# Attention scores kept in HBM by image row, then by tap, instead of by tap, then by pixel

## The chip, the cores and the metric

The kernel runs on one core of a Trainium2 chip, as one program. The metric is the device time of one execution in microseconds (us). A core has TensorE (PE, matmuls), VectorE (DVE), ScalarE (ACT) and GpSimd (POOL) for arithmetic, and sixteen DMA engines that move data between HBM and the on-chip memory SBUF. DMAs are issued here by SyncE (SP), which does no arithmetic, and by ACT; "SPq" and "ACTq" in a row are the instructions with which they do so.

## What is computed

A Mamba block (selective scan) on four 32x32 images of 96 channels comes first; the change leaves it alone. A convolutional attention block follows, and in it this part is at stake (six heads, 16 channels a head, a 7x7 window, so 49 taps):

```python
qk = concatenate([q * scale, k], axis=1)                   # 24 pictures (4 images x 6 heads), 32 channels
attn = conv7x7(qk, dm_w) + dm_b                            # 24 x 49 taps x 32 x 32
attn = softmax(attn.reshape(4, 6, 49, 32, 32) + rel_bias, axis=2)     # over the 49 taps
out = einsum("bnckhw,bnkhw->bnchw", patches7x7(v), attn)   # each pixel: 49 shifted values, weighted
x1 = shortcut + proj(out);  result = x1 + c2(gelu(c1(x1)))
```

## The kernel before

The function `attention` works through the 24 pictures (image and head) in two shapes. As PE makes the scores, a **pair** p (0 to 11) is two pictures and is made in two halves th (0 and 1) of 16 image rows each. In a half, a picture's scores stand on 49 partitions, one for each tap, with 512 pixels (16 rows of 32) along a partition. As softmax and weighting want them, a **tile** j (0 to 5) is four pictures, that is pairs 2j and 2j + 1, with image rows on the 128 partitions (four pictures of 32 rows) and 49 taps of 32 pixels along a partition. Taps have to change places with image rows in between, and this is done through a tensor in HBM, `scores_d`.

- **PE** (`score`, L1172 to L1188) makes a half with 28 taps for each of two pictures, waiting only for its input `x4` and for the bank of `sc_ps` to be free. After pairs 1, 4 and 7 it makes the q, k and v of the next image (`qkv`, L1158): four matmuls in two banks, so that the third waits until ACT has emptied the bank of the first (`left_act`).
- **ACT** (`store_scores`, L1271) copies a finished half from `sc_ps` to `sc` with a bias (L1278), and at once issues two DMAs that store it in `scores_d`, one for each picture (L1282). Behind these in its queue stand, after pairs 1, 4 and 7, the copies of q, k and v (L1252 to L1262), and at six places the exponentials of a tile, `exps(j)` (L1292): tile 0 and 3 behind the copies of pairs 1 and 7, tiles 1, 2 and 4 right behind the stores of the first half of pairs 4, 6 and 10, tile 5 in the MLP.
- **SP** (`load_scores`, L1062) waits for the two stores of a half (`sc_stored`) and then issues two loads into `at` (L1071), 16 partitions each. In the same queue, in an order written out by hand (L1101 to L1134), stand the loads of PE's next inputs (`put_x4`, L1015), the stores of v (L1059), the loads of the value windows `vw` (L1085), the stores of a finished tile's output `o_d` (L1092) and the loads `o` of it for the projection (L1099).
- **DVE** waits for all eight loads of a tile (`maximum`, L1422), takes the maximum over taps (L1426) and subtracts it in two steps (L1431), first the taps of POOL. It then weights 4 of the 7 window rows (L1338 to L1457).
- **POOL** weights the other 3 window rows of a tile (L1338 to L1355, 14 instructions), after ACT's first exponential of that tile (L1295). At the end of a tile DVE adds the two parts and normalises (L1480 to L1487), and the output goes out and comes back by DMA for the projection and the MLP of an image on PE, ACT and DVE.

Of the kernel before, what the change touches and what calls it, by code (L numbers as in the profile page):

```python
# [7 lines left out]
F32 = mybir.dt.float32  # L8
# [5 lines left out]
B, C, H, W = 4, 96, 32, 32  # L14
L = H * W
HALF = L // 2
# [15 lines left out]
K2 = WIN * WIN  # L32
R = WIN // 2
HP = H + 2 * R
IMAGES = B * HEADS
# [21 lines left out]
def cols(th, n=HALF):  # L57
    return slice(th * n, (th + 1) * n)
# [847 lines left out]
def attention(nc, t, x1, early, bn_stats, scratch):  # L906

    scores_d, v_d, o_d = scratch
    with ExitStack() as ctx:
        def sb(name, shape, dt=F32):  # L910
            return ctx.enter_context(nc.sbuf_tensor(name, shape, dt))
# [27 lines left out]
        sc = sb("sc", [128, 2, L])  # L939
# [45 lines left out]
        def pv_before(j):  # L985
            return sum(5 * n + 2 for n in DVE_ROWS[:j])
# [7 lines left out]
        def pp_before(j):  # L994
            return sum(5 * (WIN - n) - 1 for n in DVE_ROWS[:j])
# [35 lines left out]
        def left(eng, name):  # L1031

            mine = [n for n in JOB if by_dve(n) == by_dve(name)]
            eng.wait_ge(left_dve if by_dve(name) else left_act, mine.index(name) + 1)

        @block.sync
        def _(sp):
            first = [(w_up[:, :, 0:K2], t["dm_w"][0:128]), (w_low[:, :, 0:K2], t["dm_w"][128:224])]
            for i in range(2):
                rows = slice(64 * i, 64 * i + K2)  # L1040
                first += [(rel[rows, :], t["rel_bias"][:, i::2]), (dm_b[rows, :], t["dm_b"])]
            second = [(proj_w[:, :], t["proj_w"]), (proj_b[:, :], t["proj_b"]), (c1_w[:, :], t["c1_w"]),
                       (c1_b[:, :], t["c1_b"]), (c2_w[:, :, :], t["c2_w"]), (c2_b[:, :], t["c2_b"])]
            assert (len(first), len(second)) == L1_LOADS

            def load_weights(group, done):
                with nc.allow_non_contiguous_dma(reason="small weights"):
                    for dst, src in group:
                        sp.dma_start(dst, src).then_inc(done, 16)

            def put_x4(p):

                for i in range(2):
                    if i == 0 or p > 1:
                        put_image(sp, 2 * p + i)

            def store_v(b):
                left(sp, ("qkv", b, 3))
                sp.dma_start(v_d[HEADS * b:HEADS * (b + 1)].rearrange("i c n -> (i c) n"),  # L1059
                             v[32:128, b % 2].rearrange("p y x -> p (y x)")).then_inc(v_stored[b], 16)  # L1060

            def load_scores(p, th):  # L1062

                j, rows = p // 2, slice(HALF * th, HALF * th + HALF)
                if j >= 2 and p % 2 == 0 and th == 0:
                    sp.wait_ge(pv, pv_before(j - 1))
                    sp.wait_ge(pp, pp_before(j - 1))
                sp.wait_ge(sc_stored[p % 2][th], 32 * (p // 2 + 1))
                for i in range(2):
                    y = 64 * (p % 2) + 32 * i + 16 * th  # L1070
                    sp.dma_start(at[y:y + 16, j % 2, :, :],  # L1071
                                 scores_d[2 * p + i, :, rows].rearrange("k (y x) -> y k x", x=W))\
                        .then_inc(at_in[j % 2], 16)

            def load_values(j):

                if j >= 2:
                    sp.wait_ge(pv, pv_before(j - 1))
                    sp.wait_ge(pp, pp_before(j - 1))
                for b in range(4 * j // HEADS, (4 * j + 3) // HEADS + 1):  # L1080
                    sp.wait_ge(v_stored[b], 16)
                for i in range(4):
                    src = v_d[4 * j + i, 0]
                    win = bass.AP(src.tensor, src.offset, [[HP, H], [HP * HP, HD], [1, WIN * HP]])
                    sp.dma_start(vw[32 * i:32 * i + 32, j % 2].rearrange("p c r x -> p c (r x)"), win)\  # L1085
                        .then_inc(vw_in[j % 2], 16)

            def store_o(j):

                sp.wait_ge(normed, j + 1)  # L1090
                for i in range(4):
                    sp.dma_start(o_d[4 * j + i].rearrange("c (y x) -> y c x", x=W), o_t[32 * i:32 * i + 32, :, :])\  # L1092
                        .then_inc(o_stored, 16)

            def load_o(b):
                sp.wait_ge(o_stored, 64 * ((HEADS * b + HEADS - 1) // 4 + 1))
                if b:
                    sp.wait_ge(job_done, JOB["mlp", b - 1, 1])
                sp.dma_start(o[:, :], o_d[HEADS * b:HEADS * (b + 1)].rearrange("i c n -> (i c) n")).then_inc(o_in, 16)  # L1099

            sp.wait_ge(padded, 1)  # L1101
            load_weights(first, loaded[0])
            put_x4(0)
            sp.wait_ge(x4_in[0], 128)
            put_x4(1)
            load_weights(second, loaded[1])
            put_x4(2)
            store_v(0)
            load_values(0)
            for p in range(PAIRS):  # L1110
                for th in range(2):
                    load_scores(p, th)
                for n in ((), (p + 2, p + 3), (p + 3,))[p % 3]:
                    if n < PAIRS:
                        put_x4(n)
                if p % 3 == 1 and p // 3 + 1 < B:
                    store_v(p // 3 + 1)
                j = (p + 1) // 2
                if p % 2 and j < TILES:
                    load_values(j)  # L1120
                    if j >= 2:
                        store_o(j - 2)
                        if j - 2 == LAST_TILE[0]:
                            load_o(0)
            load_o(1)
            for j in range(TILES - 2, TILES):
                store_o(j)
                load_o(LAST_TILE.index(j))
            for b in range(B):
                for th in range(2):  # L1130
                    left(sp, ("mlp", b, 8 + th))
                    sp.dma_start(t["out"][b][:, cols(th)], x1[:, b, cols(th)]).then_inc(out_s, 16)
            sp.wait_ge(out_s, 32 * B)
            sp.wait_ge(o_stored, 16 * IMAGES)  # L1134
# [106 lines left out]
        def _(act):  # L1241
# [29 lines left out]
            def store_scores(p):  # L1271
                if p == 0:
                    act.wait_ge(rel_ready, 1)
                for th in range(2):
                    act.wait_ge(scored, 2 * p + th + 1)
                    if p >= 2:
                        act.wait_ge(sc_stored[p % 2][th], 32 * (p // 2))
                    nc.scalar.activation(sc[:, p % 2, cols(th)], sc_ps[:, th, :], ACT.Identity,  # L1278
                                         bias=rel[:, p % 3:p % 3 + 1]).then_inc(sc_out, 1)
                    act.wait_ge(sc_out, 2 * p + th + 1)  # L1280
                    for i in range(2):
                        act.dma_start(scores_d[2 * p + i, :, cols(th)], sc[64 * i:64 * i + K2, p % 2, cols(th)])\  # L1282
                            .then_inc(sc_stored[p % 2][th], 16)
                    if p % 2 == 0 and p and th == 0 and (p - 1) % 3 != 1:
                        exps(p // 2 - 1)
                    if p == 0 and th == 0:
                        act.wait_ge(left_dve, 3)
                        act.wait_ge(zeroed, 4)
                        for i in range(2, 4):
                            qkv(0, i)  # L1290
# [226 lines left out]


def program(nc, t):
    scratch = (nc.dram_tensor("scores_d", (IMAGES, K2, L), F32, kind="Internal").ap(),  # L1520
               nc.dram_tensor("v_d", (IMAGES, HD, HP * HP), F32, kind="Internal").ap(),
               nc.dram_tensor("o_d", (IMAGES, HD, L), F32, kind="Internal").ap())
    with ExitStack() as ctx:
        x1 = ctx.enter_context(nc.sbuf_tensor("x1", [C, B, L], F32))
        bn_stats = ctx.enter_context(nc.sbuf_tensor("bn_stats", [C, 2 * B, nc.vector.BN_STATS_DIM], F32))
        early = Early(nc, t, ctx)
        mamba(nc, t, x1, early, bn_stats, nc.dram_tensor("bc_d", (2 * B, 2 * N_ST, L), F32, kind="Internal").ap(),
              nc.dram_tensor("st_d", (2 * B, 3, N_ST, L), BF16, kind="Internal").ap())
        attention(nc, t, x1, early, bn_stats, scratch)
# [52 lines left out]
```

## Time and profile before

| | us |
|---|---|
| median of 3 runs | 1071.73 |
| lowest and highest of them | 1068.93, 1073.02 |
| the profiled execution | 1074.05 |
| its span, first to last instruction | 1072.0 |
| the attention block in it, from about | 684 |
| PE makes scores in it, from and to | 699, 984 |
| POOL weights tiles in it, from and to | 758.9, 1046.1 |

| engine | busy, us (share of the span) |
|---|---|
| PE | 986.1 (92%) |
| DVE | 882.6 (82%) |
| POOL | 881.2 (82%) |
| ACT | 515.1 (48%) |

The shares are over both blocks. Of the DMA traffic, SP's queue moved 113420 packets and 169.34 MB, ACT's queue 8832 packets and 9.09 MB; 68240 packets of all 122301 were under 512 bytes.

A row of a timeline has the start and the length in us, the engine, the line, the operation and what it writes and reads; in brackets stands how long the engine was idle before it, and what ended that. Matmuls are pipelined, so that a busy PE need not be a PE at its peak.

### The profile page before, as it was taken

How to read it: one execution, taken by the hardware profiler on the slowest of the kernel's cores; microseconds unless marked ns; L12 is line 12 of the kernel's file. 1: busy time of each engine (PE TensorE's matmuls, PEld its weight loads, DVE VectorE, ACT ScalarE, POOL GpSimd, SP SyncE). 2: the span in 40 equal slices, each digit the busy share in tenths (PEclk: the TensorE clock that was granted, in tenths of full speed). 3: DMA queues.
4: the chain of work that ended last, by engine and by line, in shares of the span. 5: the costliest groups of instructions: out<-in, count | busy, mean ns of one | idle time of the engine just before them, and what ended most of it. 6: DMA issues, size and time to landing. Idle time of an engine off the chain costs nothing. (4 is left out here: it accounts for less than half of the span.)

```text
span 1072.0 us, 9652 instructions
## 1 busy us (share of the span) xinstructions
PE 986.1 (92%) x3244; PEld 349.4 (33%) x3244; DVE 882.6 (82%) x579; ACT 515.1 (48%) x556; POOL 881.2 (82%) x375
## 2 busy tenths in 40 slices
PE   8899998999999899999998779999999999999478
PEld 3233332333333333333332223333333333333122
DVE  1489997989999999999999999600869798989982
ACT  5675846686776754766765745221203013011222
POOL 0299997989999999999999999200698999999990
PEclk8989999999999999999999999999999999999779
DMA  3466687755679767876568875258958796955103
GB/s 94 130 225 204 218 197 170 207 189 188 234 194 217 214 226 195 204 222 233 202 206 206 215 233 207 55 135 127 201 95 132 167 144 136 166 103 74 34 0 84
DMA packets 122301, 179.04 MB, mean 167 GB/s; under 512 B 68240, under 2 KB 83068, under 8 KB 122252
## 3 DMA queue, kind: packets, MB, share of 16 engines
q1 hardware_dynamic: 113420, 169.34, 62.7%
q10 hardware_dynamic: 8832, 9.09, 3.2%
q8 instruction: 26, 0.43, 0.2%
q14 instruction: 23, 0.19, 0.1%
HBM read 152.90 MB, written 12.02 MB: 154 GB/s over the span
## 5 line engine op out<-in xcount | busy, mean ns | idle before, releaser
L786 POOL TENSOR_TENSOR hc<-h,c_rep 128x1024 f32<-128x1024 f32 x191 | 446.3, 2361 | 20.5 <-DVE h L842 10.6
L842 DVE TENSOR_TENSOR_SCAN h<-a,bu 128x1024 f32<-128x1024 f32 x192 | 434.0, 2280 | 21.3 <-ACT bu L680 4.6
L480 PE MATMUL y_ps<-hc,ident 128*128 128x512 f32 x768 | 372.2, 610 | 4.3 <-POOL hc L786 3.1
L670 ACT ACTIVATE a<-dt,a_neg 128x1024 f32<-128x1024 f32 x192 | 217.1, 1142 | 101.0 <-DVE h L842 95.0
L480 PEld LDWEIGHTS y_ps<-hc,ident 128*128 128x128 f32 x768 | 141.4, 192 | 202.2 <-issue 180.3
L1338 POOL TENSOR_TENSOR prod_p<-vw,at 128x3584 f32<-128x3584 f32 x18 | 130.4, 7245 | 80.8 <-ACT at L1295 79.5
L829 DVE TENSOR_TENSOR bu<-bu,u 128x1024 f32<-128x1024 f32 x138 | 166.8, 1209 | 9.0 <-PE bu L448 8.9
L1185 PE MATMUL sc_ps<-x,w_up 128*64 128x480 f32 (+3 forms) x672 | 141.0, 570 | 1.0 <-DMA x<-qk 1.0
L1185 PE MATMUL sc_ps<-x,w_low 96*64 96x480 f32 (+6 forms) x672 | 136.5, 556 | 0.0
L796 POOL TENSOR_TENSOR b_rep<-b_rep,u 128x1024 f32<-128x1024 f32 x54 | 127.6, 2362 | 3.4 <-DMA b_rep<-bc_d 3.4
L1278 ACT ACTIVATE sc<-sc_ps,rel 128x512 f32<-128x512 f32 x24 | 16.5, 687 | 225.0 <-PE sc_ps L1185 225.0
L1345 POOL TENSOR_TENSOR prod_p<-prod_p 128x1536 f32<-128x1536 f32 (+1 forms) x36 | 104.6, 2904 | 2.8
L680 ACT ACTIVATE bu<-b_rep 128x1024 f32<-128x1024 f32 x54 | 55.3, 1023 | 69.3 <-DVE h L842 66.3
L1338 DVE TENSOR_TENSOR prod_v<-vw,e_ps 128x3584 f32<-128x3584 f32 (+1 forms) x24 | 86.5, 3604 | 0.4
L1454 DVE TENSOR_TENSOR acc_ps<-acc_ps,prod_v 128x1024 f32<-128x1024 f32 x66 | 81.3, 1231 | 2.1
L1426 DVE TENSOR_REDUCE e_ps<-at 128x32 f32<-128x1568 f32 x6 | 17.5, 2921 | 75.2 <-DMA at<-scores_d 75.2
L448 PE MATMUL bu<-st,pick 48*64 48x512 bf16 (+1 forms) x364 | 53.4, 396 | 26.9 <-DVE h L842 25.4
L1185 PEld LDWEIGHTS sc_ps<-x,w_up 128*64 128x64 f32 x672 | 47.7, 136 | 92.0 <-issue 92.0
L1185 PEld LDWEIGHTS sc_ps<-x,w_low 96*64 96x64 f32 x672 | 48.0, 136 | 83.3 <-issue 83.3
L347 PE MATMUL f_ps<-xn,w_taps 96*128 96x512 f32 x112 | 60.8, 645 | 0.0
L448 PEld LDWEIGHTS bu<-st,pick 48*64 48x64 bf16 (+1 forms) x364 | 13.8, 98 | 131.3 <-issue 64.5
L1201 PE MATMUL g_ps<-x,c_w 96*128 96x512 f32 x48 | 27.1, 714 | 17.6 <-DVE x L1418 17.5
(138 smaller groups left out, 779.3 us busy)
## 6 DMA issues: line engine op xcount, KB each, us to landing
c_rep<-bc_d SPq DMA_DIRECT2D x128, 512.0 KB, 4.3
c_rep<-bc_d SPq DMA_DIRECT2D x128, 256.0 KB, 5.2
b_rep<-bc_d SPq DMA_DIRECT2D x38, 512.0 KB, 5.8
vw<-v_d SPq DMA_DIRECT2D x24, 532.0 KB, 8.6
x<-qk SPq DMA_DIRECT2D x66, 140.0 KB, 4.4
b_rep<-bc_d SPq DMA_DIRECT2D x32, 256.0 KB, 5.6
scores_d<-sc ACTq DMA_DIRECT2D x48, 98.0 KB
at<-scores_d SPq DMA_DIRECT2D x48, 98.0 KB, 4.6
```

The lines of the kernel that those rows point to most:

```text
L347: mm = pe.matmul(out, w_taps[:, j, 0:E_LO], xn[:, i, s:s + HALF], start=(j == 0), stop=(j == TAPS - 1))
L448: mm = pe.matmul(bu[rows, k % 2, cols(th)], pick[HALF_ROWS[th], n:n + 1].to_broadcast([B_ROWS, rows.stop - rows.start]), st[HALF_ROWS[th], ...
L480: mm = pe.matmul(y_ps[:, cols(th)], ident[:, :], hc[:, k % HC_RING, cols(th)], start=(n == 0 and d == 0), stop=(n == N_ST - 1))
L670: nc.scalar.activation(a[:, k % A_RING, :], dt[:, tile % 2, :], ACT.Exp, scale=a_neg[:, kind_of(tile), n:n + 1]).then_inc(exp_done, 1)
L786: nc.gpsimd.tensor_tensor(hc[:, k % HC_RING, :], h[:, k % H_RING, :], c_rep[:, k % C_RING, :], ALU.mult).then_inc(hc_done, 1)
L796: nc.gpsimd.tensor_tensor(b_rep[:, i % B_RING, :], b_rep[:, i % B_RING, :], u[:, tile % 2, :], ALU.mult).then_inc(b_times_u, 1)
L829: nc.vector.tensor_tensor(bu[:, k % 2, :], bu[:, k % 2, :], u[:, tile % 2, :], ALU.mult)\
L842: nc.vector.tensor_tensor_scan(scan_order(h[:, k % H_RING, :], d), scan_order(a[:, k % A_RING, :], d), scan_order(bu[:, k % 2, :], d), 0.0 ...
L1185: mm = pe.matmul(out[:, 0:height, lo:hi], w[:, dx, :], x4[0:rows, (2 * p + i) % X4_RING, y:y + height, dx + lo - R:dx + hi - R], start=(n ...
L1338: return engine.tensor_tensor(prod, shifted, e[:, lo:hi].unsqueeze(2).broadcast_to([128, hi - lo, HD, W]), ALU.mult)
L1345: nc.gpsimd.tensor_tensor(prod_p[:, lo[0]:lo[1]], prod_p[:, lo[0]:lo[1]], prod_p[:, hi[0]:hi[1]], ALU.add).then_inc(pp, 1)
L1454: nc.vector.tensor_tensor(acc_v, acc_v, prod_v[:, k:k + 2], ALU.add).then_inc(pv, 1)
```

## The change

`scores_d` had, for each picture, 49 taps of 1024 pixels. It now has 32 image rows, in each of them 49 taps, in each of these 32 pixels. The stores and the loads are written for this layout; nothing else differs, and no instruction is added, removed or moved on any engine. In the programs as built, ACT's 48 stores change from 49x512 to 49x16x32, and SP's 48 loads from 16x49x32 to 16x1568.

- A store was 49 pieces of 2048 bytes; it is 784 pieces of 128 bytes, since the 16 image rows of one tap now lie 6272 bytes apart in HBM. On the SBUF side it still reads 49 partitions.
- A load was 784 pieces of 128 bytes; it is 16 pieces of 6272 bytes, one for each partition that it writes.

```diff
             def load_scores(p, th):
-                j, rows = p // 2, slice(HALF * th, HALF * th + HALF)
+                j, rows = p // 2, slice(16 * th, 16 * th + 16)
...
                 for i in range(2):
                     y = 64 * (p % 2) + 32 * i + 16 * th
                     sp.dma_start(at[y:y + 16, j % 2, :, :],
-                                 scores_d[2 * p + i, :, rows].rearrange("k (y x) -> y k x", x=W))\
+                                 scores_d[2 * p + i, rows, :, :])\
                         .then_inc(at_in[j % 2], 16)
...
                     for i in range(2):
-                        act.dma_start(scores_d[2 * p + i, :, cols(th)], sc[64 * i:64 * i + K2, p % 2, cols(th)])\
+                        act.dma_start(scores_d[2 * p + i, 16 * th:16 * th + 16].rearrange("y k x -> k y x"),
+                                      sc[64 * i:64 * i + K2, p % 2, cols(th)].rearrange("k (y x) -> k y x", x=W))\
                             .then_inc(sc_stored[p % 2][th], 16)
...
-    scratch = (nc.dram_tensor("scores_d", (IMAGES, K2, L), F32, kind="Internal").ap(),
+    scratch = (nc.dram_tensor("scores_d", (IMAGES, H, K2, W), F32, kind="Internal").ap(),
```

## Rows read from the trace of the kernel before

**Rows 1.** The chain that ended last: start, length (us), what ran.

```profile
748.44 1.98 PE g_ps L1162 x4
...
894.32 56.43 PE sc_ps L1185 x280
...
950.77 0.70 ACT sc L1278
...
951.49 0.27 ACTq L1282
...
951.79 0.32 ACTq L1282
...
952.15 0.78 ACT at L1295
...
953.00 7.26 POOL prod_p L1338
```

**Rows 2.** POOL's timeline: the first instruction of tiles 1, 2, 3 and 4.

```profile
809.10 7.27 POOL L1338 TENSOR_TENSOR prod_p<-vw,at 128x3584 f32<-128x3584 f32 x1 [3.62 <-ACT at L1295]
...
858.75 7.25 POOL L1338 TENSOR_TENSOR prod_p<-vw,at 128x3584 f32<-128x3584 f32 x1 [3.05 <-ACT at L1295]
...
905.51 7.25 POOL L1338 TENSOR_TENSOR prod_p<-vw,at 128x3584 f32<-128x3584 f32 x1 [0.17 <-POOL acc_p L1355]
...
953.00 7.25 POOL L1338 TENSOR_TENSOR prod_p<-vw,at 128x3584 f32<-128x3584 f32 x1 [0.92 <-ACT at L1295]
```

**Rows 3.** DVE's timeline: maximum and subtraction of tile 4.

```profile
947.33 2.98 DVE L1426 TENSOR_REDUCE e_ps<-at 128x32 f32<-128x1568 f32 x1 [2.99 <-DMA at<-scores_d]
950.34 1.85 DVE L1431 TENSOR_TENSOR at<-at,e_ps 128x672 f32<-128x672 f32 x2
```

**Rows 4.** Groups by line and shape, 690 to 1072 us: busy us, mean ns.

```profile
L1431 DVE TENSOR_TENSOR at<-at,e_ps 128x672 f32<-128x672 f32 x6 | 5.1, 854 | 0.2
```

**Rows 5.** ACT's timeline: the stores of pair 8, half 0, and of pair 9, half 1.

```profile
906.62 2.22 ACTq L1282 DMA_DIRECT2D scores_d<-sc  x2
...
940.10 0.62 ACTq L1282 DMA_DIRECT2D scores_d<-sc  x2
```

**Rows 6.** SP's timeline: score loads, inputs of pair 3, output stores, the load behind.

```profile
942.75 0.87 SPq L1071 DMA_DIRECT2D at<-scores_d  x2
...
749.93 0.53 SPq L1071 DMA_DIRECT2D at<-scores_d  x1
...
750.56 0.52 SPq L1015 DMA_DIRECT2D x<-qk  x1
...
1048.37 1.93 SPq L1092 DMA_DIRECT2D o_d<-o_t  x4
1051.82 0.31 SPq L1099 DMA_DIRECT2D o<-o_d  x1
```

**Rows 7.** Stretches: us; PE, PEld, DVE, ACT, POOL busy; PE clock, DMA share, GB/s.

```profile
940.50:942.50 2.00, 2.00 (x14) 0.66 (x12) 1.93 (x3) 0.00 (x0) 2.00 (x1) 1.00 0.32 100
941.00:942.00 1.00, 1.00 (x6) 0.28 (x4) 0.96 (x2) 0.00 (x0) 1.00 (x1) 1.00 0.44 137
943.50:945.50 2.00, 2.00 (x12) 0.69 (x10) 0.81 (x2) 0.00 (x0) 2.00 (x1) 1.00 0.77 100
1049.00:1051.50 2.50, 2.50 (x7) 0.97 (x6) 0.16 (x1) 0.30 (x1) 0.00 (x0) 1.00 0.66 105
```

**Rows 8.** DMA issues: count, KB each, median us from issue to landing.

```profile
o<-o_d SPq DMA_DIRECT2D x4, 384.0 KB, 4.0
...
w_out<-in_W_out SPq DMA_DIRECT2D x1, 48.0 KB, 2.1
```

**Rows 9.** PE's waits from 699 to 985 us: total, times, longest (us).

```profile
PE g_ps L1162 <- ACT qk L1252: 1.6, 3, 0.7
```

**Rows 10.** ACT's waits from 690 to 990 us: total, times, longest (us).

```profile
ACT sc L1278 <- PE sc_ps L1185: 225.0, 24, 14.3
```

**Rows 11.** PE's timeline: the first scores of pair 3.

```profile
772.83 0.60 PE L1185 MATMUL sc_ps<-x,w_up 128*64 128x512 f32 x2
```

## Prediction

> **What bounds the kernel now.** I read the chain of waits first. From 699 to 951 us it is PE making scores, with only the three points at which PE makes the next image's q, k and v in between; then it crosses ACT and stays on POOL until the last tile is weighted [rows 1]. What the reader is to see is that neither a store's data nor a load of scores stands in it. The change touches nothing but these, so it can only help where one of them is late, and hurt where it becomes late.
>
> The second view is POOL's timeline. POOL waited before tiles 1, 2 and 4 (3.62, 3.05 and 0.92 us), each time for the first exponential, and went straight from tile 2 to tile 3 [rows 2]. The question is what held the exponential back. For tile 4 the chain answers: PE ends the first half of pair 10, ACT copies it (950.77), issues its two stores (951.49 and 951.79, 0.27 and 0.32 us), and only then does the exponential start, at 952.15 [rows 1]. DVE's part was ready before: the maximum starts at 947.33, when the loads have landed, the subtraction at 950.34 [rows 3], and its first step takes 0.854 us [rows 4], so that the exponential's input stood ready at 951.19. Between the loads and the path there are thus 952.15 - 951.19 = **0.96 us of slack** for tile 4. Tiles 1 and 2 wait in the same way behind the stores of pairs 4 and 6; what they should lose first is taken up again by POOL's 0.92 us before tile 4, so 0.96 us stands for all.
>
> **The stores.** The two stores of a half are issued at 940.10 [rows 5], and SP issues the loads that wait for them at 942.75 [rows 6]: 2.65 us. The DMA engines were busy at a share of 0.32 over the 2 us in which the data moved, 0.32 x 2.0 x 16 = 10.2 us of engine time for 98 pieces of 2048 bytes; and in the middle of it the share was 0.44, which is 7 of 16 engines [rows 7]. A store runs on seven engines, then, and the data take 10.2 / 7 = 1.46 us. The new store still starts from 49 partitions, so I keep seven engines.
>
> What a piece of 128 bytes costs, two rows show. The loads of now: 0.77 x 2.0 x 16 = 24.6 us of engine time for 1568 pieces read, 15.7 ns each. The stores of a tile's output, 32 rows x 16 channels x 4 pictures = 2048 pieces of 128 bytes written to HBM: 0.66 x 2.5 x 16 = 26.4 us, 12.9 ns each [rows 7]. On seven engines 1568 pieces take 1568 x 12.9 ns / 7 = 2.9 us to 1568 x 15.7 ns / 7 = 3.5 us, which is 1.4 to 2.0 us more than now. As an upper end, the output stores kept 16 engines for 2.5 us with 128 pieces each, 19.5 ns a piece with all gaps counted: 224 pieces on an engine give 4.4 us, 2.9 us more. I take 1.7 us, the middle of the two busy times, since a queue that is always full has no gaps of issue.
>
> The Trainium skill speaks against this change: its page "DMA: Bandwidth & Descriptors", section "Specifications", gives 512 bytes as the least transfer for line rate and says that below this the DMA engine reads, modifies and writes. By that, each small write would carry a read with it; this trace's 12.9 ns for a write against 15.7 ns for a read of the same size does not show it. It is a rival below.
>
> **The loads.** From the first load's issue at 942.75 [rows 6] to the start of the maximum at 947.33 [rows 3] are 4.58 us. A new load has one piece for each of 16 engines, so 12.5 KB an engine in a pair. Two rows enclose it: a small load lands 2.1 us after its issue, and `o`, 384 KB in 96 rows of 4 KB, 24 KB an engine, in 4.0 us [rows 8]. The second load is issued 0.34 us after the first (0.87 us for both, 0.53 of it the second [rows 6]). That gives 2.4 to 4.3 us, a gain of 2.2 to 0.3; I take the middle, 3.4 us, a gain of 1.2 us, since its bytes are half of `o`'s.
>
> **Store and load together** come 1.7 - 1.2 = 0.5 us later (from 1.4 - 2.2 = -0.8 to 2.9 - 0.3 = +2.6). The slack of 0.96 us covers 0.5. At the upper end 2.6 - 0.96 = 1.6 us would reach POOL. And what lies below zero gains nothing: an input of the exponential that comes earlier still waits behind PE's half and ACT's stores at tiles 1, 2 and 4. Tile 0 would start earlier, and POOL would wait longer before tile 1.
>
> **ACT's issues.** This is the term that reaches the path. ACT does its next step when its second store has been issued. For 49 pieces on an idle queue that takes 0.27 and 0.32 us [rows 1]; for a pair of 784 pieces SP needs 0.30 and 0.53 [rows 6]. I take the same for ACT, since the number of pieces is the same: 0.24 us more for a pair. Bounds are nothing, if it is the number of engines that counts, and 2.22 - 0.62 = 1.6 us, the price of the store of pair 8, which was issued while the queue was still full of other transfers [rows 5].
>
> Queued behind a pair of stores on ACT are, after pairs 1, 4 and 7, the copies of q for which PE already waits: 1.6 us in three waits [rows 9], the first before the group at 748.44, the others after pairs 4 and 7 [rows 1]. Each grows by 0.24, and PE moves the later halves with it: 0.72 us. Behind the first half of pair 10 stands the exponential of tile 4: another 0.24 us. Sum: 4 x 0.24 = **+1.0 us** (0 to 6.4). At the other halves the issue is hidden: ACT waits 225 us for PE before its 24 copies, 9.4 us each [rows 10]; PE doesn't need `sc_ps` emptied earlier, since ACT copies before it issues.
>
> **What else is moved past.** SP waits for each half's stores with `put_x4`, `store_v`, `load_values` and `store_o` queued behind. PE's inputs are issued a pair or more ahead of their use (pair 3's from 750.56 on [rows 6], for a PE that starts it at 772.83 [rows 11]), so a wait that is longer by 2 us costs nothing there. The value windows of tile 2 and later wait for the end of the tile two before them anyway. The bytes are the same; only SP's queue loses 48 x 768 small pieces and ACT's gains 48 x 735.
>
> **The sum.** Store and load 0, ACT's issues +1.0: the profiled execution of 1074.05 would become 1075.0. Its time is 0.2% above the median of the runs shown, 1071.73, and the same step from there gives **1072.7 us**.
>
> **Rivals.** *The second store blocks ACT.* 112 pieces for each of seven engines in one store might not go out before ACT's queue has drained. Then a pair costs 1.6 us more at each of the four places that ACT keeps waiting, 6.4 us in all: 1078.1 us, slower. It decides from 5.4 / 4 = 1.35 us a pair. For it speaks pair 8's store [rows 5]; against it, that SP issues 784 pieces in 0.53 us behind another 784, and that three of the four places have no other transfer under way. Chance 0.13.
>
> *Small writes cost a read too.* A piece then takes 12.9 + 15.7 = 28.6 ns, a pair 224 x 28.6 = 6.4 us, 4.9 more than now; less 1.2 for the load and 0.96 of slack this leaves 2.8 us at tile 4, and 0.7 through PE: 1075.2 us. It is slower by 0.3%, which a measurement can't tell from none. This is what the Trainium skill's rule would make of it. Against it are the 2048 small writes [rows 7], all landed 3.45 us after their first issue, 1051.82 - 1048.37 [rows 6]. Chance 0.12; that it goes beyond 0.5% takes some 39 ns a piece.
>
> *The load matters more than I think*, and a tile starts earlier. The largest gain that I find is the 0.17 us before tile 3 and what noise adds: 1071.5 us. A gain of 0.5% would need a wait for scores on the path, and the chain has none. Chance 0.05.
>
> *It doesn't do what it says*: the stores might be joined into larger pieces. They are 49x16x32 in the program, with 6272 bytes between the rows in HBM, so I give this no chance of its own.
>
> **How the numbers follow.** The forecast, +0 to +2.6 us about 1072.7, has 0.70; the rivals have 0.13, 0.12 and 0.05. The range runs from 1069.5, the forecast less the spread of the runs shown (1068.93 to 1073.02 about 1071.73), to 1077.0, which takes in the second rival, the upper end for the loads (1.6 more) and a blocking store up to 1.3 us a pair. What is left out is most of the first rival and some spread, under 0.2. Half a percent, 5.4 us, is about what a measurement of this kernel can tell from no change. Slower by more: the first rival and a little of the second, 0.14. Faster by more: 0.03. Within: 0.83.
>
> **What would show it.** ACT's queue should carry 8832 + 48 x 735 = 44112 packets, SP's 113420 - 48 x 768 = 76556. The stores' stretch should show a DMA share near 0.44 for about 3 us, and SP's loads 1.5 to 2 us later behind ACT's stores than 2.65. From SP's first load to the maximum it should be 3 to 4 us, not 4.58. ACT's second store should take about 0.5 us, PE's three waits for q 0.6 each or more, and POOL should start tile 4 about 1 us later, still released by ACT and not by DVE. A second store above 1.3 us would make the prediction wrong, or small writes at 39 ns, or a load of 6272-byte rows that lands later than now.

## The result and the profile after

The changed kernel takes 1076.65 us (median of 20 runs, 1071.07 to 1080.31), the kernel before 1072.80 beside it (20 runs): a ratio of 1.004, 95% interval 1.0026 to 1.0053. The medians are 3.9 us apart; by the interval it is 2.8 to 5.7. The forecast was 1.0 us more, about 1072.7; the time lies inside the range given (1069.5 to 1077.0) and within half a percent of before, but the step is almost four times the one forecast. That the time lies in the range is owed to the range's width: its upper end was drawn for late loads, small writes with a read and blocked stores.

The first thing to see in the profile is that single executions can't be laid side by side by their spans. The page of the changed kernel begins so:

```profile
span 1069.0 us, 9652 instructions
...
## 3 DMA queue, kind: packets, MB, share of 16 engines
q1 hardware_dynamic: 76556, 169.34, 59.9%
q10 hardware_dynamic: 44112, 9.09, 5.2%
```

Its span is 3.0 us *shorter* than the 1072.0 of before. The reason stands ahead of all that the change touches. The two PE timelines, first the changed kernel's, then that of before, where PE makes its first score (start, length, engine, line, operation):

```profile
693.83 1.08 PE L1185 MATMUL sc_ps<-x,w_up 128*64 128x512 f32 x4 [0.43 <-DMA x<-qk]
```

```profile
699.02 1.08 PE L1185 MATMUL sc_ps<-x,w_up 128*64 128x512 f32 x4 [1.02 <-DMA x<-qk]
```

The Mamba block ended 5.2 us earlier in this execution; over all profiles taken for this study that point lies between 691 and 702 us. So I count every time of the attention block from PE's first score. So counted, tile 4 starts on POOL at 254.0 in the two profiles of the kernel before and at 256.0 in the two of the changed kernel, and the span ends at 373.0 and 372.7 against 375.2 and 375.3. **The attention block itself costs 2.0 us more up to tile 4 and 2.2 to 2.6 us in all**, which two profiles of each kernel repeat to 0.3 us.

POOL's timeline of the changed kernel, the first instruction of tiles 1, 2 and 4 (the line is one higher than before, since the diff adds one):

```profile
804.71 7.25 POOL L1339 TENSOR_TENSOR prod_p<-vw,at 128x3584 f32<-128x3584 f32 x1 [4.58 <-ACT at L1296]
...
855.18 7.25 POOL L1339 TENSOR_TENSOR prod_p<-vw,at 128x3584 f32<-128x3584 f32 x1 [3.94 <-ACT at L1296]
...
949.82 7.26 POOL L1339 TENSOR_TENSOR prod_p<-vw,at 128x3584 f32<-128x3584 f32 x1 [1.30 <-ACT at L1296]
```

Counted from 693.83 these are 110.88, 161.35 and 255.99; [rows 2] counted from 699.02 gives 110.08, 159.73 and 253.98. The tiles are late by 0.80, 1.62 and 2.01 us: the loss grows in steps along PE's way, and each tile is still released by ACT.

The chain of waits of the changed kernel, at pair 1, pair 4 and pair 10 (start, length, what ran), answers to [rows 1]:

```profile
741.74 0.27 ACTq L1282
...
742.05 0.70 ACTq L1282
...
742.80 0.79 ACT qk L1252
...
813.82 0.27 ACTq L1282
...
814.43 1.09 ACTq L1282
...
815.70 0.79 ACT qk L1252
...
947.89 0.27 ACTq L1282
...
948.20 0.73 ACTq L1282
...
948.98 0.77 ACT at L1296
```

The reader is to see the second store of each pair: 0.70, 1.09 and 0.73 us. In the same chain of before it is 0.32, 0.27 and 0.32:

```profile
747.24 0.32 ACTq L1282
...
819.23 0.27 ACTq L1282
```

From the end of ACT's copy of the half to its copy of q the changed kernel needs 742.80 - 741.72 = 1.08 us after pair 1 where the kernel before needed 0.70, and 1.91 after pair 4 where it needed 1.07. PE's waits of the changed kernel in the scores' stretch (total, times, longest) say the same, against 1.6, 3, 0.7 in [rows 9]:

```profile
PE g_ps L1162 <- ACT qk L1252: 3.2, 3, 1.6
```

**The 2.0 us close.** PE's waits grew by 1.6. From ACT's first store of pair 10 to the exponential it is 948.98 - 947.89 = 1.09 us, where it was 952.15 - 951.49 = 0.66 [rows 1]: 0.43 more. 1.6 + 0.43 = 2.03, and tile 4 is 2.01 late. By steps: +0.38 after pair 1 and +0.43 at the exponential are 0.81 for tile 1 (0.80 measured); with 0.84 after pair 4, 1.65 for tile 2 (1.62).

Counted from ACT's first store of their half, the scores came no later. The changed kernel's stores, loads and maximum for tile 4 on the timelines of ACT, SP and DVE:

```profile
936.50 0.98 ACTq L1282 DMA_DIRECT2D scores_d<-sc  x2
```

```profile
940.38 0.77 SPq L1071 DMA_DIRECT2D at<-scores_d  x2
```

```profile
943.63 2.95 DVE L1427 TENSOR_REDUCE e_ps<-at 128x32 f32<-128x1568 f32 x1 [2.83 <-DMA at<-scores_d]
946.62 1.85 DVE L1432 TENSOR_TENSOR at<-at,e_ps 128x672 f32<-128x672 f32 x2
```

Store to load is 3.88 us (2.65 before), load to maximum 3.25 (4.58 before): 1.23 more and 1.33 less. The subtraction's first step was done about 0.86 us after 946.62, at 947.5, and the exponential started at 948.98: 1.5 us of slack where there had been 0.96 (counted from PE's first score, the input came 1.5 us later and the exponential 2.0). Two stretches around the stores issued at 936.50 (the last three values are PE's clock, the DMA engines' share and GB/s):

```profile
937.50:940.50 3.00, 3.00 (x18) 0.99 (x16) 2.90 (x4) 0.00 (x0) 2.92 (x2) 1.00 0.43 62
938.00:939.00 1.00, 1.00 (x8) 0.42 (x6) 0.96 (x2) 0.00 (x0) 1.00 (x1) 1.00 0.60 93
```

0.43 x 3.0 x 16 = 20.6 us of engine time for 1568 pieces is 13.2 ns a piece, close to what the output's small stores cost in [rows 7] (12.9).

### The profile page after: what moved, and what is told of

It reads as the page before. It is cut to its first block and busy times, and to the rows that moved or that the text cites. A ratio compares the mean times of both kernels' runs of the same rounds, so it can differ in the third digit from the quotient of the medians.

```text
span 1069.0 us, 9652 instructions
## 1 busy us (share of the span) xinstructions
PE 984.3 (92%) x3244; PEld 349.3 (33%) x3244; DVE 877.5 (82%) x579; ACT 514.6 (48%) x556; POOL 881.5 (82%) x375
## 3 DMA queue, kind: packets, MB, share of 16 engines
q1 hardware_dynamic: 76556, 169.34, 59.9%
q10 hardware_dynamic: 44112, 9.09, 5.2%
## 5 line engine op out<-in xcount | busy, mean ns | idle before, releaser
L347 PE MATMUL f_ps<-xn,w_taps 96*128 96x512 f32 x112 | 58.3, 621 | 0.6 <-ACT var L538 0.6
## 6 DMA issues: line engine op xcount, KB each, us to landing
c_rep<-bc_d SPq DMA_DIRECT2D x128, 256.0 KB, 5.1
b_rep<-bc_d SPq DMA_DIRECT2D x32, 256.0 KB, 5.8
```

Of the source, the lines that this page charges most:

```text
L347: mm = pe.matmul(out, w_taps[:, j, 0:E_LO], xn[:, i, s:s + HALF], start=(j == 0), stop=(j == TAPS - 1))
```

## Experiments

The theory after the comparison: the loss is ACT's time to issue the second store, at the three groups of copies and at tile 4's exponential. The rival: the scores land later, and tile 4 waits for them. The table counts from PE's first score to POOL's start of tile 4 and to the end of the span, in one profile each, beside the ratio to the kernel before.

| version | tile 4 | end | ratio (95%) |
|---|---|---|---|
| before | 253.98 | 372.98 | |
| before, repeated | 253.97 | 372.72 | 0.9995 (0.9978 to 1.0012) |
| changed | 255.99 | 375.17 | 1.004 (1.0026 to 1.0053) |
| changed, repeated | 255.97 | 375.32 | 1.0029 (1.0007 to 1.005) |
| before, stores split in two | 256.61 | 375.34 | 1.0012 (0.9991 to 1.0034) |
| changed, copies of q ahead of stores | 254.08 | 373.11 | 1.0014 (0.9994 to 1.0033) |
| changed, copies and exponentials ahead | 254.18 | 372.96 | 0.9992 (0.997 to 1.0014) |
| before, copies and exponentials ahead | 252.61 | 371.61 | 0.9992 (0.9976 to 1.0008) |
| changed, stores of 64 rows | 256.68 | 376.06 | 1.003 (1.0013 to 1.0047) |
| the same, copies and exponentials ahead | 251.62 | 370.70 | 0.9987 (0.9968 to 1.0006) |
| changed stores, small loads | 266.66 | 385.53 | 1.0123 (1.0101 to 1.0145) |
| the same, copies and exponentials ahead | 260.85 | 379.90 | 1.0075 (1.0046 to 1.0104) |
| small stores and small loads by tap | 269.37 | 388.89 | 1.0138 (1.0107 to 1.0169) |
| changed, stores issued by SP | 274.82 | 393.60 | 1.0189 (1.0162 to 1.0217) |

From tile 4 to the end all of them take 118.7 to 119.5 us, so little is won or lost behind tile 4; the two profiles of the changed kernel take 0.2 to 0.6 us more there than the two of before, which is the difference between 2.0 and 2.2 to 2.6.

**The two kernels again**, to see what a profile repeats.

> The kernel before once more, for a second profile of it. If the first profile is typical, it is 254.0 us from PE's first score to POOL's start of tile 4 and 373.0 from PE's first score to the last instruction, within 0.2 us, and the rest of the scatter between runs (699.0, 693.8 and 698.6 us up to PE's first score in three profiles) lies ahead of the attention block. If the attention block itself scatters by a microsecond or more, the 2.2 us between the profiles of the two layouts mean little. Ratio 1.000.

> The changed kernel once more, for a second profile of it and an interval of its own. Theory A (ACT's longer issue of stores is the whole cost): from PE's first score to POOL's start of tile 4 it takes 256.0 us as in the first profile, against 254.0 before, PE's three waits for q are 3.2 us in all, ACT's second store 0.7 us; the time is 2 us above before (ratio 1.002) and what the first comparison showed beyond that is scatter of the rest. Theory B (the scores arrive later): DVE's maximum ends the wait of the exponential at tiles 1, 2 and 4, and the time moves with that. Theory C (more is lost after tile 4, where DVE serves both the weighting and the MLP): 256.0 us again, but more than 119.2 us from POOL's start of tile 4 to the end; ratio about 1.004.

The attention block repeats to 0.02 us at tile 4 and 0.3 us at the end, while PE's first score comes at 699.02, 698.98, 693.83 and 698.58. A difference of 2 us in this block is read more surely from one profile of each than from a dozen times.

**ACT's work ahead of its stores.** In the changed kernel and in the kernel before, the copies of q after pairs 1, 4 and 7 and the exponentials of tiles 1, 2 and 4 go ahead of the half's two stores. The third run moves the copies alone.

```diff
+                    early_copies = p % 3 == 1 and p // 3 + 1 < B and th == 1
+                    if early_copies:
+                        for i in range(2):
+                            qkv(p // 3 + 1, i)
+                    if p % 2 == 0 and p and th == 0 and (p - 1) % 3 != 1:
+                        exps(p // 2 - 1)
                     act.wait_ge(sc_out, 2 * p + th + 1)
...
-                    if p % 2 == 0 and p and th == 0 and (p - 1) % 3 != 1:
-                        exps(p // 2 - 1)
...
-                    for i in range(4):
+                    for i in range(2, 4):
                         qkv(p // 3 + 1, i)
```

> The changed layout, with ACT's urgent steps put ahead of its stores: the two copies of q after pairs 1, 4 and 7, and the exponentials of tiles 1, 2 and 4. The stores are the same, a little later. Theory A: PE's three waits for q fall from 3.2 us to near 0 and the exponential of tile 4 starts right after ACT's copy, 1.1 us earlier; from PE's first score to POOL's tile 4 about 252 us, that is 4 us less than the changed kernel and 2 less than before; ratio to before 0.997 to 0.999. Theory B: nothing is gained, since scores arrive as late as before or later; 256 us and 1.002 to 1.004.

> The layout of before, with the copies of q after pairs 1, 4 and 7 and the exponentials of tiles 1, 2 and 4 ahead of ACT's stores. Theory A (what ACT has queued ahead of these steps is on the path, in either layout): PE's three waits of 1.6 us go, the 0.62 us ahead of the exponential too; the input of the exponential is ready 0.96 us before it now, so that tile 4 starts some 2 us earlier, at 252 us, then released by DVE; ratio 0.998. Theory B (PE's rate and the scores' arrival alone): 254 us, ratio 1.000.

> The changed kernel with only the copies of q (both images' channel groups) after pairs 1, 4 and 7 put ahead of that half's two stores; the exponentials stay behind the stores. Theory (ACT's issue): PE's 3.2 us of waits for the copies go; tile 4 then runs into the scores' arrival as in the version with both moved, so it starts 254.2 to 254.9 us after PE's first score (256.0 in the changed kernel), ratio 0.999 to 1.001. Rival (the issue costs only where the exponential stands behind it): 255.5 to 256.0, ratio 1.003.

With both moved, the changed kernel is rid of PE's 3.2 us of waits for the copies and gains 1.8 us at tile 4; with the copies alone, 1.9. Thus the loss stands behind ACT's stores, as the theory has it. But tile 4 does not gain the whole of the waits, and the chain of the version with both moved tells why: now it leads through the scores.

```profile
932.87 0.27 ACTq L1288
...
933.18 6.34 DMA scores_d<-sc
...
939.54 0.30 SPq L1071
...
945.79 0.86 DVE at L1436
...
946.68 0.77 ACT at L1300
```

The stores that took 3.9 us to SP's load in the changed kernel take 6.7 here, since they now go out while the inputs and scores ahead of them are still moving: the DMA engines' share was 1.25 in the first microsecond behind the issue (933 to 934 us), and in the changed kernel it was down to 0.51 in the last one before it (935.5 to 936.5). The rival was wrong for the change as it stands and becomes right as soon as ACT's issue is out of the way. The kernel before gained 1.4 us from the same edit.

**ACT's issue alone.** The layout, the loads and the bytes of before; each store goes out as two DMAs of 8 image rows (and the two waits for stores count 64 for 32).

```diff
                     for i in range(2):
-                        act.dma_start(scores_d[2 * p + i, :, cols(th)], sc[64 * i:64 * i + K2, p % 2, cols(th)])\
-                            .then_inc(sc_stored[p % 2][th], 16)
+                        for part in range(2):
+                            c = slice(HALF * th + HALF // 2 * part, HALF * th + HALF // 2 * (part + 1))
+                            act.dma_start(scores_d[2 * p + i, :, c], sc[64 * i:64 * i + K2, p % 2, c])\
+                                .then_inc(sc_stored[p % 2][th], 16)
```

> The layout of before, but each of ACT's stores goes out as two DMAs of 8 image rows (49 pieces of 1024 bytes each), so that a pair of stores costs ACT four issues instead of two and nothing else changes. Theory (ACT's issue time stands on PE's and tile 4's path): four issues of 0.27 to 0.32 us are 1.2 us a pair, 0.6 us more than before at the three groups of copies and at tile 4's exponential. Tile 4 starts 4 x 0.6 = 2.4 us later after PE's first score, at 256.4 us instead of 254.0, PE's waits for the copies grow from 1.6 to about 3.4 us, and the time is about 1.002 of before. Rival (later scores cost the time): the loads move by at most the 0.6 us of the issue, less than the slack of 0.96 us, and tile 4 starts at 254.0 to 254.3.

The chain at pair 10, and PE's waits:

```profile
948.54 0.27 ACTq L1284
...
948.84 0.32 ACTq L1284
...
949.19 0.33 ACTq L1284
...
949.55 0.33 ACTq L1284
...
949.93 0.77 ACT at L1297
```

```profile
PE g_ps L1162 <- ACT qk L1252: 3.5, 3, 1.2
```

From first store to exponential it is 1.39 us, 0.73 more than before, and PE's waits are 1.9 longer: 2.63, and tile 4 starts 2.63 us later. With the old layout and longer issues the block costs what the changed kernel's costs. The time's own interval (0.9991 to 1.0034) includes both this and nothing; the trace alone decides here.

**Stores of 64 rows.** 64 instead of 49 tap rows in HBM; a store leaves 64 partitions.

```diff
-                                 scores_d[2 * p + i, rows, :, :])\
+                                 scores_d[2 * p + i, rows, 0:K2, :])\
...
-                                      sc[64 * i:64 * i + K2, p % 2, cols(th)].rearrange("k (y x) -> k y x", x=W))\
+                                      sc[64 * i:64 * i + 64, p % 2, cols(th)].rearrange("k (y x) -> k y x", x=W))\
...
-    scratch = (nc.dram_tensor("scores_d", (IMAGES, H, K2, W), F32, kind="Internal").ap(),
+    scratch = (nc.dram_tensor("scores_d", (IMAGES, H, 64, W), F32, kind="Internal").ap(),
```

> The changed layout with 64 tap rows for 49: a store reads 64 partitions (15 rows of them never read again) and can be split over 16 engines, 64 pieces each instead of 112 on seven. If the issue of ACT's second store goes by the pieces for each engine, it falls from 0.7 us to about 0.5, PE's waits from 3.2 to some 2.5 us and the time by some 0.8 us against the changed kernel; if by all pieces (1024 for 784), it rises to about 0.85 us. In either case the DMA share in the stores' stretch goes from 0.44 to near 1.0 and the data take about 2 us for 3. Theory B: the scores come 1 us earlier and the time falls by as much.

Its windows in the middle of the stores issued at 939.23, and its chain at pair 10:

```profile
941.00:942.00 1.00, 1.00 (x8) 0.30 (x5) 0.97 (x2) 0.00 (x0) 1.00 (x1) 1.00 0.96 143
```

```profile
950.62 0.58 ACTq L1282
...
951.24 0.69 ACTq L1282
...
951.98 0.78 ACT at L1296
```

The share reached 0.96 where 49 partitions gave 0.60. The Trainium skill, page "DMA: Bandwidth & Descriptors", section "Why a DMA increments its semaphore by 16 and not by 1", says that such a DMA takes the largest number of engines up to 16 that divides the outermost dimension of both sides; for 49 that is 7, for 64 it is 16. The shares go the way of this rule but don't show its 7: 0.60 of 16 is 9.6 engines. By it an engine would have 64 pieces of a store instead of 112, and the issue does not go by that: the first store took 0.58 us instead of 0.27, the second 0.69 instead of 0.70. The data were quicker (store to load 3.57 us instead of 3.87), yet tile 4 started 0.7 us later, because a pair of issues costs 1.31 us instead of 1.01. Earlier data with a later tile: this speaks against the rival a second time. Nor does a store's issue go by all of its pieces (1024 for 784, 31% more), by which the second would have taken more than 0.9 us.

The same stores with ACT's work ahead of them (the diff of ACT's work above and the one here, taken together):

> The changed kernel with 64 tap rows a picture in HBM, so that a store leaves 64 partitions, and with the copies of q and the exponentials of tiles 1, 2 and 4 ahead of the half's stores. Theory: with ACT's issue off the path, what counts is when the scores land; from 64 partitions a quiet half's loads were issued 3.57 us after the stores instead of 3.87, so tile 4 starts 253.7 to 254.3 us after PE's first score (254.2 from 49 partitions), ratio 0.998 to 1.001, where the same stores without the reorder gave 256.7 and 1.003. Rival (the longer issue of 1.31 us a pair still delays the path, or the extra 15 rows load the queues): 255 or later, ratio above 1.002.

This is the best version: tile 4 at 251.6, 4.4 us ahead of the changed kernel and 2.4 ahead of the kernel before, and its exponential no longer waits for scores. It is also 2.1 us better than the expectation's own range (253.7 to 254.3): with 49 partitions the same order still had tile 4 wait for its scores, which from 64 it does not. ACT's and POOL's rows of tile 4:

```profile
947.39 0.75 ACT L1300 ACTIVATE at<-at 128x672 f32<-128x672 f32 x1
```

```profile
948.22 7.24 POOL L1343 TENSOR_TENSOR prod_p<-vw,at 128x3584 f32<-128x3584 f32 x1 [0.44 <-ACT at L1300]
```

Its median is 1069.52 us against 1071.80 beside it; the interval, 0.9968 to 1.0006, just includes no difference from the kernel before.

**The loads apart.** The changed stores, but rows of `at` with 36 floats a tap, so that a load is 784 pieces of 128 bytes again; and the same with ACT's work ahead.

```diff
-        at = sb("at", [128, 2, K2, W])
+        at = sb("at", [128, 2, K2, W + 4])[:, :, :, 0:W]
```

> The changed kernel with 36 floats for 32 between the taps of `at` in SBUF: the stores and the HBM layout are those of the change, the loads are 784 pieces of 128 bytes again. This takes the loads' part of the change away. Loads land 1.3 to 1.5 us later. Theory A: the slack of the exponential behind ACT's stores is 1.5 us in the changed kernel (input ready at 253.7, start at 255.2 us), so that nothing or at most 0.2 us comes of it: 256.0 to 256.2 us to tile 4. Theory B: 1.3 us or more, 257.3 us. If the 15 us that the layout with 192 bytes between rows lost come from small pieces on both sides, they come back here; if they come from that row pitch in HBM, they don't.

> The version with the changed stores and with loads in pieces of 128 bytes again (taps 36 floats apart in SBUF), with the copies of q and the exponentials of tiles 1, 2 and 4 ahead of the half's stores. It tells where the 10.7 us of the version without the reorder lie. Theory (scores land late because small loads hold up SP's queue and its neighbours; ACT's issue is only a part): tile 4 starts 263 to 266 us after PE's first score (266.7 without the reorder, 256.0 in the changed kernel), ratio about 1.010. Rival (ACT's blocked issues are the place): PE's 5.4 us of waits and the exponential's share go, and tile 4 starts at 255 to 260, ratio 1.000 to 1.005.

This was a miss, as was the version by tap below, which was run first. I took the loads to be worth next to nothing, and small loads cost 10.7 us at tile 4. The chain of the first of the two, and PE's waits:

```profile
947.18 0.27 ACTq L1282
...
947.49 8.72 DMA scores_d<-sc
...
956.23 0.54 SPq L1071
```

```profile
PE g_ps L1162 <- ACT qk L1252: 5.4, 3, 3.7
```

The stores of tile 4's last half need 9.0 us to SP's load, though in quiet halves of the same run (the last of tiles 0, 2, 3 and 5) it is still 3.9. ACT's second store after pair 4 takes 3.3 us. So both ends suffer, where the stores go out among loads that still move: the DMA engines' share was 1.34 in the 3 us behind the issue (947 to 950 us), and 0.43 in the 3 us that the changed kernel's stores took. One more thing differs from the loads of before: with gaps in SBUF, SP took 1.23 us to issue a pair, not 0.87. It can't be the whole, since the version by tap issues its loads in 0.87 us and loses more. With ACT's work ahead tile 4 comes 5.8 us earlier but is still 6.9 late against before; its chain shows an even longer store:

```profile
933.63 0.27 ACTq L1288
...
933.94 10.68 DMA scores_d<-sc
```

Tile 4 at 260.85 lies between the two expectations: neither ACT's issue nor the landing of scores holds the 10.7 us alone; the new order takes back 5.8 of them, and for the rest tile 4 waits for its scores.

**By tap, small on both sides.** Rows of 32 pixels, 48 floats apart in HBM, so that stores and loads are both pieces of 128 bytes.

```diff
-                                 scores_d[2 * p + i, rows, :, :])\
+                                 scores_d[2 * p + i, :, rows, 0:W].rearrange("k y x -> y k x"))\
...
-                        act.dma_start(scores_d[2 * p + i, 16 * th:16 * th + 16].rearrange("y k x -> k y x"),
+                        act.dma_start(scores_d[2 * p + i, :, 16 * th:16 * th + 16, 0:W],
...
-    scratch = (nc.dram_tensor("scores_d", (IMAGES, H, K2, W), F32, kind="Internal").ap(),
+    scratch = (nc.dram_tensor("scores_d", (IMAGES, K2, H, 48), F32, kind="Internal").ap(),
```

> The layout of before by tap and row, with rows 48 floats apart, so that stores are 784 pieces of 128 bytes as in the changed kernel and loads 784 pieces of 128 bytes as in the kernel before: the stores' side of the change alone. Theory A: as slow as the changed kernel, 256 us to tile 4, ACT's second store 0.7 us, ratio 1.002 to 1.004; the loads' 1.2 us don't matter. Theory B: the scores are now later by the stores' 1.3 us with no gain at the loads, so that it is slower than the changed kernel by about 1 us (tile 4 released by DVE's subtraction).

Tile 4 came at 269.4 us, where 256 to 257 were expected, and 2.7 us after that of the version with small loads; PE's waits were 5.9 us. Here a quiet half's store to load was 5.15 us (the last of tile 0), not 3.87, though the number and size of pieces are the same; what the 192-byte pitch does was not taken apart.

**Stores issued by SP**, ahead of its loads, so that ACT issues none.

```diff
+                sp.wait_ge(sc_out, 2 * p + th + 1)
+                for i in range(2):
+                    sp.dma_start(scores_d[2 * p + i, 16 * th:16 * th + 16].rearrange("y k x -> k y x"),
+                                 sc[64 * i:64 * i + K2, p % 2, cols(th)].rearrange("k (y x) -> k y x", x=W))\
+                        .then_inc(sc_stored[p % 2][th], 16)
...
```

> The changed layout with the same stores issued by SP, just ahead of the loads that wait for them, and none by ACT. Theory A: PE's three waits fall from 3.2 us to near 0, the exponential of tile 4 stands right behind ACT's copy, and tile 4 starts 2 to 3 us earlier than in the changed kernel (253 to 254 us), unless SP, which works its queue in order, issues a store late behind its other transfers; then DVE's maximum is what tile 4 waits for. Theory B: no change, 256 us, or later by what SP delays the stores.

SP's timeline, where ACT's copy of the half had started at 926.93:

```profile
921.52 9.65 SPq L1097 DMA_DIRECT2D o_d<-o_t  x4
931.29 2.02 SPq L1070 DMA_DIRECT2D scores_d<-sc  x2
936.58 0.78 SPq L1076 DMA_DIRECT2D at<-scores_d  x2
937.40 1.10 SPq L1070 DMA_DIRECT2D scores_d<-sc  x2
```

The stores stand behind the four output stores, and the next half's behind the wait for this one. PE's waits for the copies are gone, and tile 4 is 19 us late. SP needs as long for a pair of these stores as ACT did: 1.10 us at 937.40, and its second store took 0.71 to 0.78 us in 13 of the 24 pairs. The price is thus one of the store and not of ACT; but an issue taken off ACT must not land in a queue that works in order and waits.

## Why the prediction was wrong in size, point by point

- **Where the bound lies, and that neither stores nor loads stand in it:** right. The chain still runs over PE and crosses ACT at the same places, and tile 4 is still released by ACT.
- **ACT's issues: the step that failed.** The four places, and that each waits for the second store, were right, and runs with the issue moved off the path or lengthened alone showed it. The price was wrong. I took the second store's 0.53 us from SP, "since the number of pieces is the same"; it measured 0.70 us on a quiet queue and 1.09 after pair 4. Of the bounds 0 and 1.6 us a pair, 0.24 was taken as if it were the middle. A pair cost 0.39 us more at pairs 1 and 7, 0.84 at pair 4, and 0.43 at the exponential, 2.0 in all where I had 1.0. A row of SP's loads was no price for these stores, though the number of pieces is the same. It is not the engine: SP, too, took 0.71 us or more for the second store in 23 of 24 pairs. Direction and partitions differ (a store from 49, a load into 16); which of them sets the price, and why the second store of a pair costs more than the first, was not taken apart.
- **Stores:** 1.7 us later was taken, 1.23 measured, below my lower bound of 1.4, though 13.2 ns a piece was right. Of the 1.23, 0.39 is the later issue of the second store. The sign of a share near 0.44 for about 3 us came as a mean (0.43 over 3.0 us) but not as a level: it was 0.60 at its height. Shares above 1 occur in other stretches of these traces (1.35 from 938 to 941 us in the run with small loads), so a share is not a count of engines, and reading 0.44 as 7 of 16 was no proof. The pair of 0.60 and 0.96 for 49 and 64 partitions shows that the partitions matter, not that a store has seven engines.
- **Loads:** 1.2 us earlier was taken, 1.33 measured. With the stores that is 0.1 us earlier, not 0.5 later; covered either way, as said.
- **What else is moved past: too short.** I said that SP's queue "only" loses small pieces. That loss is what keeps the change from costing 12.7 us at tile 4: with the same stores and small loads (issued in 1.23 us a pair) it does. The net of 2.0 us is a near balance of two much larger effects, of which I had priced only the quiet halves.
- **Rivals.** The blocking second store came nearest: after pair 4 the pair cost 0.84 us more than before, of which 0.39 is the price on a quiet queue, so that at most some 0.45 was blocking, at one place and not 1.6 at four. Elsewhere it took up to 3.8 us, where ACT had time. Small writes with a read each, which the Trainium skill, page "DMA: Bandwidth & Descriptors", section "Specifications", would have for pieces under 512 bytes: 13.2 ns a piece against 15.7 for a small read of before [rows 7] shows no sign of an added read.
- **The signs named:** 44112 and 76556 packets came as worked out; so did PE's three waits of 0.6 or more (3.2 in all), 3 to 4 us from load to maximum (3.25) and tile 4 released by ACT. SP's loads were to come 1.5 to 2 us later behind the stores and came 1.23 later. Tile 4 came 2.0 us later instead of about 1, and the second store 0.7 instead of 0.5.

**What stays open.** The trace accounts for 2.2 to 2.6 us, the times give 3.9 (2.8 to 5.7) and, in the repeat, 3.1 (0.8 to 5.4). The rest does not stand in the attention block of the profiles, and the Mamba block, which holds the scatter of several us, has the same instructions in both kernels. The recorded executions tell where to look: each has a mean granted clock of TensorE (as a share of full speed), and where that is lower the time is longer. The kernel before took 1073.3 us on average in its 13 executions at 0.968 and 1071.0 in its 16 at 0.971; the changed kernel took 1076.9 in 5 and 1073.3 in 4. Over all, the changed kernel's 32 executions had a mean of 0.9682, and the 91 of the kernel before for which one is on record 0.9705. With one straight line in the clock for both kernels, the changed one is 2.3 us longer at the same clock (95% about 1.6 to 3.0), which is what the trace shows; without it, 3.9. So the rest goes with the clock of these executions. Whether the change had a part in that clock, or chance alone, is not shown.

## What to carry to other kernels

The engine that issues a DMA pays for its shape, and what stands behind it in that engine's queue pays too: before turning few long pieces into many short ones, look at what is queued behind the issue, and move a critical activation ahead of it. Price an issue by a row of the same direction, partitions and number of pieces, or give it a wide bound. And when a change makes one side of a transfer small and the other large, rows from a quiet stretch price neither side: here it counted what a store met in the stretches in which both queues were full.

## What the runs showed of the hardware

- Second stores of a pair on ACT's quiet queue took 0.32 us for 49x512, 0.70 for 49x16x32 and 0.69 for 64x16x32; first ones 0.27, 0.27 and 0.58. The 49x16x32 pair took SP 1.10 us where ACT needed 1.01. SP's load pair took 0.87 us for 784 pieces a load, 1.23 for 784 with gaps in SBUF and 0.77 for 16, so that issue time did not follow the number of pieces.
- Small loads with large stores are the kernel before; small stores with large loads put tile 4 2.0 us later, small stores with small loads 12.7 us. In the last, stores whose loads were issued 3.9 us behind them in quiet took 9.0 and, with ACT's order changed, 11.0 us.
- From 64 partitions one of 24 second stores on ACT's queue took more than 1.4 us (2.3); from 49, in the changed kernel, four did (1.7, 2.2, 3.0 and 3.8; in its repeat five), though 64 rows are a third more pieces.
